# Spreading the scatters of the second slot table over more steps of a fused attention and expert kernel

**Trace summary.** The page is one execution under the profiler, slowest core; times in us unless marked ns, Lnnn a source line. Parts: engine busy times, 40 slices in busy tenths (PEclk is TensorE's granted clock), DMA queues, the critical chain, the costliest instruction groups (busy, mean ns, idle before and its releaser), DMA issues.

```text
span 1275.3 us, 33459 instructions
## 1 busy us (share of the span) xinstructions
PE 1154.6 (91%) x9266; PEld 968.4 (76%) x9266; DVE 1003.4 (79%) x4414; ACT 930.7 (73%) x3587; POOL 631.2 (49%) x669
## 2 busy tenths in 40 slices
PE   1989898885899999999999999999999999999995
PEld 1778776664777888888888888888888888888874
DVE  4776977954778888888888888888888888888863
ACT  2777576563767778777877787787787777778774
POOL 1333287777775555444455544445454444545300
PEclk9999899897999999999999999999999999999998
DMA  9685431010122222122222214222222222222121
GB/s 217 195 258 174 133 97 35 14 17 14 29 31 39 36 27 37 31 34 35 34 33 31 36 31 100 35 34 29 35 33 33 35 33 37 27 37 33 28 65 18
DMA packets 93856, 71.15 MB, mean 56 GB/s; under 512 B 19959, under 2 KB 86974, under 8 KB 93406
## 3 DMA queue, kind: packets, MB, share of 16 engines
q0 software_dynamic: 38208, 23.38, 14.9%
q1 hardware_dynamic: 47150, 41.45, 10.9%
q10 hardware_dynamic: 8320, 4.19, 1.3%
HBM read 42.33 MB, written 35.03 MB: 61 GB/s over the span
## 4 chain that ended last, share of the span: by engine, by line
PE 63%; POOL 10%; issue 10%; DVE 10%; ACT 2%; SPq 2%; DMA 1%; DVEq 0%; POOLq 0%; ACTq 0%
PE p_s L937 12%; PE p_o L964 11%; POOL slots_dram L587 8%; PE p_acc L974 6%; PE p_qk L803 3%; PE p_t L898 3%; PE p_qk L805 3%; PE p_qk L804 3%; PE p_h L803 3%; PE p_h L804 3%; PE p_h L805 3%; PE p_t L911 2%; DVE masked_s L1235 2%; PE p_v L805 2%; PE p_v L803 2%
## 5 line engine op out<-in xcount | busy, mean ns | idle before, releaser
L716 ACT ACTIVATE probs<-masked_s,neg_max 128x256 f32<-128x256 f32 (+1 forms) x1024 | 455.5, 448 | 163.7 <-DVE neg_max L1235 160.6
L1235 DVE CUSTOM_DVE_ANT_0 masked_s<-p_s,mask 128x256 f32<-128x256 f32 (+1 forms) x1024 | 304.6, 352 | 60.6 <-PE p_s L937 58.7
L621 POOL DMA_INDIRECT sum_dram<-yu,slot x144 | 228.5, 1586 | 202.6 <-ACT yu L745 159.3
L964 PE MATMUL p_o<-probs,vs 128*64 128x256 f32 (+1 forms) x2048 | 226.3, 341 | 49.5 <-DVE vs L1257 31.1
L606 POOL DMA_INDIRECT xu<-xn_dram,slot x144 | 150.9, 1048 | 224.9 <-PE p_o L866 126.2
L937 PE MATMUL p_s<-qk 64*128 64x256 f32 (+1 forms) x2048 | 239.1, 352 | 0.1
L964 PEld LDWEIGHTS p_o<-probs,vs 128*64 128x64 f32 x2048 | 131.9, 137 | 121.4 <-DVE vs L1257 70.2
L705 ACT ACTIVATE qk<-p_qk,bqk 128x256 f32<-128x256 f32 x512 | 213.2, 472 | 4.1 <-DMA bv_bb<-in_L_attn_bv 3.8
L937 PEld LDWEIGHTS p_s<-qk 64*128 64x128 f32 x2048 | 178.1, 188 | 34.9 <-issue 3.4
L1271 DVE TENSOR_TENSOR hb<-p_h,b 128x512 f32<-128x512 f32 x208 | 143.3, 689 | 72.0 <-PE p_h L805 71.2
L716 ACT ACTIVATION_READ_ACCUMULATOR probs<-masked_s,neg_max 128x1 f32 x1024 | 194.7, 190 | 0.0
(11 more groups left out here) (156 smaller groups left out, 2419.1 us busy)
## 6 DMA issues: line engine op xcount, KB each, us to landing
xnT_dram<-xnT SPq DMA_DIRECT2D x32, 256.0 KB, 3.2
xT<-xnT_dram SPq DMA_DIRECT2D x30, 256.0 KB
xg<-in_L_attn_source SPq DMA_DIRECT2D x16, 256.0 KB, 4.7
xs<-in_L_attn_source ACTq DMA_DIRECT2D x8, 512.0 KB, 6.1
xn_dram<-xg SPq DMA_DIRECT2D x16, 256.0 KB, 4.2
sum_dram<-yout POOLq DMA_DIRECT2D x32, 128.0 KB
xu<-xn_dram,slot POOLq DMA_INDIRECT x144, 2.6
sum_dram<-yu,slot POOLq DMA_INDIRECT x144
```

The lines of the kernel that those rows point to most:

```text
L621: pool.indirect_dma_start(out=sum_dram[:, :], out_offset=bass.IndirectOffsetOnAxis(ap=slot[:, u.j, 0:1].bitcast(U32), axis=0), in_=yu[:, u ...
L716: ins = act.activation(probs[:, p % 2, hh, cols], masked_s[:, p % 2, hh, cols], ACT.Exp, bias=neg_max[:, p % 2, hh, kt:kt + 1], scale=-1.0 ...
L964: ins = pe.matmul(p_o[rows, kt * P:L], vs[:, p % 2, kt, rows], probs[:, p % 2, hh, QOFF[kt]:QOFF[kt] + QCOLS[kt]], start=(kt == 0), stop=( ...
L1235: ins = dve.tensor_tensor_reduce(out=masked_s[:, p % 2, hh, cols], in0=p_s[hh][:, cols], in1=mask[:, 0:QCOLS[kt]], scale=-SCALE, scalar=-M ...
```

**Starting point.**

| what | value |
|---|---|
| median time of 3 runs (lowest to highest) | 1278.87 us (1277.45 to 1279.4) |
| time of the profiled execution, its span | 1277.11 us, 1275.3 us |
| TensorE busy in the span | 1154.6 us (91%) |
| GpSimd busy in the span | 631.2 us (49%) |
| scatters of the slot tables (L587): count, busy, idle before them | 128, 125.5 us, 38.9 us |
| TensorE busy in 240-280, 280-320, 320-360, 360-400 us | 35.93, 22.50, 35.28, 36.37 us of 40 |
| TensorE busy in 440-480 us | 38.44 us of 40 |
| GpSimd's idle time ahead of gathers, until a transpose of TensorE, 440-600 us | 24.0 us |
| loads of the two slot tables (L481) start at | 256.4 and 384.4 us |

**Computes.**

```python
def reference(x, ...):                       # x: 32 x 256 x 128
    xn = _layernorm(x, axis=-1)
    # attention: q, k, v from xn, softmax over the queries, heads @ Wc + bc
    # experts, with idx, cw from the gate of each token:
    idx = jax.lax.top_k(biased, TOP_K)[1]
    cw = jnp.sum(jax.nn.one_hot(idx, E) * weights[..., None], axis=1)
    h1 = jnp.einsum('td,efd->etf', xt, w1) + b1[:, None, :]
    h3 = jnp.einsum('td,efd->etf', xt, w3) + b3[:, None, :]
    y = jnp.einsum('etf,edf->etd', swiglu(h1 * h3), w2) + b2[:, None, :]
    routed = jnp.einsum('te,etd->td', cw, y)
    return x + attention(xn) + routed + shared(xn)
```

**Patch.** The scatters of the second table are issued two a step in steps 40 to 47 (sequence 5) and one a step in steps 48 to 95 (sequences 6 to 11). Those of the first table stay as they are. SyncE loads the second table behind the reloads that follow sequence 15, where it did so behind those that follow sequence 7.

```diff
     SCATTERS = 4
     SCATTERS_LATE = 9
+    SLOTS_AFTER = 8
     SCATTER_STEPS = -(-2 * HT // SCATTERS)
...
-            reload(FIRST_R // 2, FIRST_R // 2 + 1)
+            reload(FIRST_R // 2, SLOTS_AFTER)
             load_slots(HALVES - 1)
-            reload(FIRST_R // 2 + 1, done_in // 2 + 1)
+            reload(SLOTS_AFTER, done_in // 2 + 1)
...
                 late = max(part - first, 0)
-                n0 = (part - late) * SCATTERS + late * SCATTERS // 2
-                n1 = n0 + (SCATTERS // 2 if part >= first else SCATTERS)
+                early = SCATTERS if h == 0 else SCATTERS // 2
+                n0 = (part - late) * early + late
+                n1 = n0 + (1 if part >= first else early)
                 for n in range(n0, min(n1, 2 * HT)):
...
-                    for part in range(2 * SCATTER_STEPS):
+                    for part in range(2 * HT):
                         h = half_at(b, s, SCATTERS_LATE + part)
```

**Outcome.** New time over old: 0.9773, so faster.

The changed kernel takes 1248.70 us (median of 4 runs, 1247.69 to 1251.47), the kernel before 1278.16 us beside it: a ratio of 0.9773 with a 95% interval of 0.9758 to 0.9789, or about 29 us less.

What follows compares the result with a forecast made beforehand. Where the change acts, GpSimd's in-order queue was taken to set the time, not TensorE. Terms of -17.1 - 11.9 + 1 = -28 us took 1278.9 to 1251 us, 8 times in 10 between 1246 and 1259 us.

Steps and rivals of the forecast that it cites:

- The stall: Ahead of sequence 6's first gather: 16 scatters (20.2 us) leave GpSimd's queue, so TensorE's whole 17.1 us wait goes.
- The pace behind it: Sequences 6 to 8: no longer bound by GpSimd, the three take 111.9 us instead of 123.8, 11.9 us less.
- The moved scatters: Sequences 8 to 11: 32 moved scatters, 10.1 us of queue a sequence, fit in GpSimd's idle time.
- The 1 us that was allowed for late gathers: Allowance of 1 us in all for steps where a gather comes late.
- The load: Later load of the second table: delays nothing, as sequence 18 is the first to read that half.
- The other side: Sequences 8 to 11: no real slack, 32 scatters each push a late gather, 40 us more, 1291 us; chance of slower 0.02.

**Why the prediction was right.**

The changed kernel takes about 29 us less (ratio 0.9773). The main cause: GpSimd issues gathers, adds and scatters from one queue in order, and the kernel before put more scatters there than it has room for. So the first gather of sequence 6 came so late that TensorE stood for 17.1 us (18.3 us of the gain), and sequences 6 to 8 ran at GpSimd's pace (10.9 us). Spreading the scatters moved them into time in which GpSimd was idle. Four measurements carry this. With four scatters a step in sequence 5 and one a step behind it, the stall stayed, only the second part came, and the kernel took 10.8 us less than before. With two a step throughout, the stall went but the three sequences behind it took 131.1 instead of 112.9 us, and the kernel took 11.5 us less than before. With memsets of 13.1 us put where scatters had been taken away, TensorE stood again for 11.5 us. With no second scatters at all the kernel took 1247.25 us, against 1246.99 us for the changed kernel.

**The stall.** The prediction took 16 scatters of 1.26 us (20.2 us) off the queue ahead of the first gather, and let the whole 17.1 us of TensorE's idle time go. Counted from the same earlier add of GpSimd (at 228.14 us before and 229.41 us after), the first gather came 20.0 us sooner. It started at 279.36 us and not near 277.9 us mostly because the queue already stood 1.3 us later at that add, and that did not matter, as TensorE came at 283.71 us. The stretch between the evictions of sequences 4 and 5 fell from 49.9 to 31.6 us, 18.3 us. The mechanism held, and the term was 1.2 us short. It counted only the idle time, but TensorE was also slower behind it: from the transpose that ended the stall to the eviction of sequence 5 it was 3.3 us before (300.68 to 304.0) and 2.4 us after (283.71 to 286.1), which is 0.9 of the 1.2 us. The windows of the kernel before over the stall and the 17 us behind it show the clock (window, length, then busy us of each engine, the granted TensorE clock, DMA share, GB/s):

```profile
286.00:303.00 17.00, 2.32 (x11) 1.66 (x13) 0.57 (x3) 1.01 (x3) 12.30 (x15) 0.57 0.03 5
303.00:310.00 7.00, 6.73 (x46) 5.11 (x43) 5.61 (x27) 4.57 (x19) 4.88 (x7) 0.84 0.08 20
310.00:320.00 10.00, 9.90 (x79) 8.28 (x78) 8.28 (x36) 7.71 (x32) 7.46 (x9) 1.00 0.19 22
```

The granted clock was 0.57 across the stall, close to the lower level of 1.2 GHz, and back at 1.00, the 2.4 GHz level, from 310 us on. In the TensorE timeline of the same kernel the eight matmuls of one step's scores take this long right after the stall and one step later:

```profile
301.08 1.65 PE L937 MATMUL p_s<-qk 64*128 64x256 f32 x8
...
307.11 0.92 PE L937 MATMUL p_s<-qk 64*128 64x256 f32 x8
```

The Trainium skill, "TensorE: Matmul & The Clock Gate", section "Part 1: The HAM clock gate", says that the array runs at 1.2 GHz when it has been idle and at 2.4 GHz when it has been kept busy. These rows agree: 1.65 us against 0.92 us for the same work. In the changed kernel, which has no such stall, the clock over 254.5 to 286.1 us was 1.00:

```profile
254.50:286.10 31.60, 29.25 (x244) 23.69 (x244) 20.39 (x99) 23.94 (x94) 23.35 (x27) 1.00 0.12 21
```

**The pace behind it.** The prediction had sequences 6 to 8 at GpSimd's pace before (123.8 us) and at the steady pace after (three times 37.3 us), 11.9 us less. They took 112.9 us, 10.9 us less. The mechanism was right and the pace was 0.3 us a sequence too fast. About half of that is the scatters' doing: without any of them these three still took 112.4 us.

**The moved scatters.** The prediction held that 10.1 us of scatters a sequence fit in GpSimd's idle time in sequences 8 to 11, and allowed 1 us for late gathers. They fit: TensorE has no wait for a gathered tile between 254 and 600 us, and sequences 9 to 11 still take 111.9 us together. GpSimd's waits of all kinds between 440 and 600 us shrank from 84.2 to 65.1 us instead. The 1 us that was allowed for late gathers stood for something that did not occur; by its size it covered the slower pace of sequences 6 to 8, which is luck.

**The load.** The later load of the second slot table was priced at nothing. With the later load alone the time stayed as it was (ratio 1.0002).

**The sum.** -17.1 - 11.9 + 1 = -28 us was forecast, 1251 us. The spans give -18.3 - 10.9 + 0.4 + 0.2 = -28.6 us, and the time was 1248.70 us. The misses of the terms (1.2 us too little, 1.0 us too much, and an allowance of 1 us of which 0.6 us came, from elsewhere) have opposite signs and nearly cancel, so the total is closer than the terms are.

**The other side.** The rival had each of the 32 scatters in sequences 8 to 11 push a late gather, for 1291 us. The room in the queue explains why not. With two scatters a step, sequence 7 took 45.7 us with GpSimd hardly waiting for another engine, so by estimate its gathers and adds hold 45.7 - 16 x 1.27 = 25.4 us of the queue. With one a step that makes 25.4 + 8 x 1.27 = 35.6 us, which is less than the 37.3 us that a sequence takes, and with two it is the 45.7 us measured. The slack is thus under 2 us a sequence, as the prediction's "little to spare" has it. A single late gather is also forgiven: between 399 and 420 us of the changed kernel TensorE took up a tile 4.3 to 5.6 us after its gather started, and the data landed 2.5 to 3.5 us after it. No run set this margin apart.

**What to carry to other kernels.**

Look for stages in which an engine that is half idle over the whole span is full, and read its queue there by the distance from start to start of its instructions, not by its busy share. Deferrable work on such a queue belongs where the queue has waits for others, at a rate that leaves the queue's total below the time of the bounding engine: here one a step (an estimated 35.6 of 37.3 us a sequence) was free and two were not. A long idle time of TensorE can be worth slightly more than its length, as the granted clock was low here for some microseconds behind it: with 17.1 us idle, the stretch up to the next eviction was 18.3 us longer.

**What the runs showed of the hardware.**

An indirect DMA of 128 pairs occupies GpSimd's queue for 1.26 to 1.27 us from start to start though it moves only 1 KB (0.96 us busy and 0.30 us of issue), a gather of 128 rows for 1.0 us and an accumulating scatter for 1.6 us, both without their issue time. The Trainium skill, "DMA: Bandwidth & Descriptors", section "SWDGE vs HWDGE vs iDMA", says that DMAs issued from GpSimd have their descriptors computed by software on its own cores. No run here sets that work apart. The runs show only that GpSimd is busy for each of them, and that it is this time in the queue which delays the next gather: memsets that moved no data through DMA delayed it too, by 12.7 us for 13.1 us of queue.

Not expected was that three dependent memsets of 540 columns took 1.78 us together, under 0.6 us each, with almost nothing between them, where about 0.87 us each had been reckoned. And the short copy of the slots lasts 0.19 to 0.20 us behind a scatter, but 0.77 to 0.80 us where it is recorded as starting before the add ahead of it ends; this doesn't lengthen the queue much, as the copy then ends about 0.2 us behind that add (452.45 against 452.24 us in the kernel before).
